# Attention layers of a graph network: neighbour sums with the weights stationary, and all logits made on VectorE

## The chip, the cores and the metric

The kernel runs on one core of a Trainium2 chip. The time is device microseconds of one execution, lower is better. TensorE's clock has two levels, 1.2 and 2.4 GHz; the profile gives the granted clock as a share of the higher one.

## The reference

Four graph layers over 3125 nodes and 103125 edges (x is 3125 x 96), each added to x and normalised. The change concerns the first, which is three graph attention layers one after the other, of four heads each:

```python
h = (x @ W).reshape(N, H, C)
alpha_s = jnp.einsum('nhc,hc->nh', h, a_src)
alpha_d = jnp.einsum('nhc,hc->nh', h, a_dst)
e = jax.nn.leaky_relu(alpha_s[src] + alpha_d[dst], NEG_SLOPE)
m = jax.ops.segment_max(e, dst, num_segments=N)
ex = jnp.exp(e - m[dst])
den = jax.ops.segment_sum(ex, dst, num_segments=N)
msg = h[src] * (ex / (den[dst] + 1e-16))[:, :, None]
out = jax.ops.segment_sum(msg, dst, num_segments=N).reshape(N, H * C) + b
```

followed by a relu. The other three layers (sum pooling with an MLP, dot-product attention over the edges, messages with edge features and an MLP) are left as they are.

## The kernel before

The nodes are cut into 25 tiles of 128. The attention is done densely: a table in DRAM, `log_counts`, holds for each pair of nodes the logarithm of the number of edges between them (a very negative number where there is none), and a logit of destination row and source column is that entry plus a bias of the row and a clamped term of the column. `gat_attend` (L832) does one layer.

**Loops.** The destination tiles stand in 7 blocks of 3 or 4 tiles (`BLOCK_TILES`). A block is done in 12 runs: three chunks of source tiles (9, 8 and 8) by four heads. A run has one unit per source tile, so a block has 100 units and a layer 700. For each unit TensorE transposes the logits of the block's tiles (L1287, one 128x128 matmul per tile) into one bank of `psE`, ScalarE takes the exponential (L1181) into `prob`, and after every four units TensorE multiplies by the values `hx` into `psO` (L1271, `values`).

**Logits.** They are made per run, two runs ahead, in three rotating buffers `logit` (`AHEAD`, `L_BUFS`). A buffer comes free when TensorE has transposed the last unit of the run three before. There are two ways. For the third and fourth tile of a block (`ADDED`), VectorE writes the clamped term (`clamp`, L1068: one instruction of two scalar operations on `src_row`), and GpSimd issues a DMA that adds the table's rows to it in SBUF (`add_masks`, L991). For the first two tiles (the kept ones), SP loads the table's rows into `mask` (L977, four buffers, each used by four heads), ScalarE adds the row's bias (`add_bias`, L1158, in front of units 1 and 5), and VectorE adds the clamped term of the column (`finish_logit`, L1077: a three-operand instruction, two of them tensors).

**Column terms.** The bias of a row needs the highest source term among its neighbours. It is found through sums of powers: `sum_tops` (L1235) multiplies the neighbour table `joins` (fp8, loaded tile by tile into two buffers `joined`, L971) by `weight` (bf16), with the table's tile stationary and the 128 weight columns moving, 25 matmuls per destination tile into `psX`. These stand in TensorE's queue among the units, three behind each unit from run 3 of the block before on. `columns` (L1043) on VectorE takes the exponents out of the sums and works out `dst_bias` and `low_bias`, nine steps that each wait for the one before, after run 8. `psX` is shared with the turning of a block's output (`turn_output`, L1253, in run 1 of the next block; `output`, L1079, on VectorE).

**GpSimd's second job.** Between the adding DMAs GpSimd scatters edge rows for a later layer: `edge_scatter` (L771), 247 indirect DMAs of 128 rows in a layer (L823), with list loads and copies for every 13. They are dealt out over the runs: after issuing the adding DMAs of run r+2 GpSimd does the scatters up to `steps_done(r)`, some three per run.

**Order.** Each engine's program is unrolled in this order; SP's loads are sorted by the unit in which their buffer is expected to come free. In layers 1 and 2 the layer starts with its projection, and the rows of source terms are spread over the partitions by TensorE (`spread_row`, L1209) and kept by ScalarE (L1138).

## Time and profile before

| | us |
|---|---|
| median of 3 runs | 5889.93 (5848.05 to 5898.68) |
| the profiled execution | 5884.58, of it the span 5882.6 |
| main loop of attention layer 0, 1, 2 | 650.5, 691.4, 649.0 |
| busy in the span: TensorE, VectorE, ScalarE, GpSimd | 3576.3, 3120.9, 2624.6, 3881.5 |

The main loop is the stretch from the first transposes of logits to the last block's end; the three together are a third of the span. Engines work side by side, so busy times don't add up to the span. In the rows below, a line is named by its number in the kernel, PE is TensorE, PEld its weight loads, DVE VectorE, ACT ScalarE and POOL GpSimd. A wait is put down to the engine that ended it; "issue" is time in which the engine waited for nothing that the profile shows.

### The profile page before, as it was taken

The numbers are of one execution on the slowest core, as the hardware profiler recorded it, in microseconds if no ns is written. First come the engines' busy times: TensorE is split into PE (matmuls) and PEld (weight loads), VectorE is DVE, ScalarE is ACT, GpSimd is POOL, SyncE is SP. The second block draws the span as 40 slices with busy tenths as digits, with TensorE's granted clock in tenths as the row PEclk, the third lists the DMA queues.
The fourth block names the chain that finished last, engine by engine and source line by source line (L and its number), as shares of the span: only waits on it lengthen the run. The fifth ranks groups of instructions, "written<-read, shape, count | busy, mean of one in ns | idle before, by whom it ended". The sixth has DMA issues, their size and how long they took to land. (4 is left out here: it accounts for less than half of the span.)

```text
span 5882.6 us, 68109 instructions
## 1 busy us (share of the span) xinstructions
PE 3576.3 (61%) x25247; PEld 2239.5 (38%) x25248; DVE 3120.9 (53%) x3383; ACT 2624.6 (45%) x4143; POOL 3881.5 (66%) x3309
## 2 busy tenths in 40 slices
PE   3212122221034799988999989997867781677764
PEld 2211111111034455555555455554433330455542
DVE  4545555554289555545555255555579992333323
ACT  1000000000033788878988589894059891222211
POOL 2888888888883677657877277773020787777772
PEclk7555555555566899999999599998989995777765
DMA  7222222222299799748997279975542342332222
GB/s 297 20 19 19 18 20 6 1 1 9 0 310 338 167 198 191 155 100 177 193 192 151 63 156 203 188 156 146 184 165 79 108 130 75 108 81 76 73 52 24
DMA packets 426907, 683.75 MB, mean 116 GB/s; under 512 B 177394, under 2 KB 272113, under 8 KB 422484
## 3 DMA queue, kind: packets, MB, share of 16 engines
q0 software_dynamic: 236096, 287.22, 32.5%
q1 hardware_dynamic: 172148, 350.48, 17.4%
q10 hardware_dynamic: 18336, 41.70, 2.1%
q8 instruction: 204, 3.34, 0.2%
q14 instruction: 123, 1.01, 0.1%
HBM read 540.73 MB, written 138.43 MB: 115 GB/s over the span
## 5 line engine op out<-in xcount | busy, mean ns | idle before, releaser
L331 POOL DMA_INDIRECT counts<-plcell_add,plcell_slot x806 | 1253.9, 1556 | 367.5 <-issue 223.8
L1710 POOL DMA_INDIRECT emxg<-xtab,emsrc x856 | 947.6, 1107 | 452.5 <-issue 259.3
L715 ACT ACT_TABLE_LOAD x1 | 1.3, 1283 | 1595.8 <-PE mtps L703 1595.8
L378 PE MATMUL plpsR<-plpiece,plbefore 128*128 128x500 bf16 (+1 forms) x81 | 47.1, 582 | 822.0 <-DVE plranked L508 808.7
L1287 PE MATMUL ga1psE<-ident,ga1logit 128*128 128x128 f32 (+1 forms) x2500 | 431.8, 301 | 47.6 <-DMA ga1logit<-log_counts 21.2
L423 DVE TENSOR_REDUCE plnlow<-plsame 128x13 f32<-128x1664 bf16 x62 | 117.0, 1888 | 647.8 <-DMA counts<-plcell_add,plcell_slot 647.7
L1794 PE MATMUL dotbanks<-emmsg,emsame 128*128 128x96 f32 x1712 | 314.5, 343 | 238.3 <-DVE emsame L1974 230.9
L1181 ACT ACTIVATE ga1prob<-ga1psE,ga1src_fifth 128x512 f32<-128x512 f32 (+2 forms) x700 | 405.2, 661 | 119.0 <-PE ga1psE L1287 116.3
L1181 ACT ACTIVATE ga0prob<-ga0psE,ga0src_fifth 128x512 f32<-128x512 f32 (+2 forms) x700 | 404.4, 666 | 82.2 <-PE ga0psE L1287 78.5
L1181 ACT ACTIVATE ga2prob<-ga2psE,ga2src_fifth 128x512 f32<-128x512 f32 (+2 forms) x700 | 404.6, 666 | 77.8 <-PE ga2psE L1287 73.3
L1287 PE MATMUL ga0psE<-ident,ga0logit 128*128 128x128 f32 (+1 forms) x2500 | 403.3, 288 | 52.5 <-DMA ga0logit<-log_counts 22.8
L1794 PEld LDWEIGHTS dotbanks<-emmsg,emsame 128*128 128x128 f32 x1712 | 285.0, 249 | 386.2 <-issue 384.5
L1287 PE MATMUL ga2psE<-ident,ga2logit 128*128 128x128 f32 (+1 forms) x2500 | 403.4, 288 | 46.9 <-DMA ga2logit<-log_counts 23.4
L1287 PEld LDWEIGHTS ga1psE<-ident,ga1logit 128*128 128x128 f32 (+1 forms) x2500 | 283.3, 149 | 288.5 <-issue 161.4
L1077 DVE SCALAR_TENSOR_TENSOR ga1logit<-src_row,ga1least,ga1logit 128x1024 f32<-128x1024 f32 (+1 forms) x168 | 223.3, 1333 | 310.5 <-ACT ga1logit L1158 310.4
L1077 DVE SCALAR_TENSOR_TENSOR ga2logit<-src_row,ga2least,ga2logit 128x1024 f32<-128x1024 f32 (+1 forms) x168 | 223.2, 1333 | 286.0 <-ACT ga2logit L1158 286.0
L1077 DVE SCALAR_TENSOR_TENSOR ga0logit<-src_row,ga0least,ga0logit 128x1024 f32<-128x1024 f32 (+1 forms) x168 | 223.8, 1336 | 284.4 <-ACT ga0logit L1158 284.4
L1287 PEld LDWEIGHTS ga0psE<-ident,ga0logit 128*128 128x128 f32 (+1 forms) x2500 | 271.6, 143 | 264.6 <-issue 154.1
L1287 PEld LDWEIGHTS ga2psE<-ident,ga2logit 128*128 128x128 f32 (+1 forms) x2500 | 271.7, 143 | 258.6 <-issue 157.4
L1889 ACT ACTIVATE emmsg<-emmsg 128x384 f32<-128x384 f32 x214 | 111.9, 523 | 569.2 <-DVE emmsg L1989 567.2
L823 POOL DMA_INDIRECT sorted_edges<-ga2sstage,ga2sslot x247 | 307.3, 1244 | 74.6 <-issue 69.1
L823 POOL DMA_INDIRECT sorted_edges<-ga0sstage,ga0sslot x247 | 303.3, 1228 | 74.6 <-issue 69.1
(403 smaller groups left out, 8586.9 us busy)
## 6 DMA issues: line engine op xcount, KB each, us to landing
ga0logit<-log_counts POOLq DMA_DIRECT2D x88, 512.0 KB, 7.3
ga1logit<-log_counts POOLq DMA_DIRECT2D x88, 512.0 KB, 7.6
ga2logit<-log_counts POOLq DMA_DIRECT2D x88, 512.0 KB, 7.8
counts<-plzeros SPq DMA_DIRECT2D x32, 1250.0 KB
mthalf<-counts SPq DMA_DIRECT2D x50, 800.0 KB
log_counts<-mtlogs SPq DMA_DIRECT2D x25, 1600.0 KB
ginhalf<-counts SPq DMA_DIRECT2D x50, 800.0 KB
dotlogs<-log_counts ACTq DMA_DIRECT2D x25, 1600.0 KB
```

Of the source, the lines that this page charges most:

```text
L331: nc.gpsimd.indirect_dma_start(counts[w][:, :], bass.IndirectOffsetOnAxis(ap=cell_slot[:, g % 2, j:j + 1], axis=0), cell_add[:, g % 2, j:j ...
L378: nc.tensor.matmul(psR[:, f // RANK_BANK, 0:k * BINS], before[:], piece[:, n % 2, f:f + k, :].rearrange("p t b -> p (t b)"), start=True, s ...
L423: step(nc.vector.reduce_sum(nlow[:], same[:], axis=AX.X))
L715: nc.scalar.activation(logs[:, n % OUTS, q, :], ps[:, u % 3, 0:BW], ACT.Ln, bias=tiny[:, 0:1], scale=math.e).then_inc(log_made, 1)
L823: nc.gpsimd.indirect_dma_start(edges["sorted"][:, :], bass.IndirectOffsetOnAxis(ap=slot[:, m, t:t + 1], axis=0), stage[:, k, t, :], None). ...
L1077: nc.vector.scalar_tensor_tensor(part, src_row[:, h, first:first + width], least[:, block_first[j] + q, h:h + 1], part, ALU.max, ALU.add). ...
L1181: nc.scalar.activation(prob[:, u % P_BUFS, 0:width], psE[:, u % E_BUFS, 0:width], ACT.Exp, bias=src_fifth[:, tile(r, t), h:h + 1]).then_in ...
L1287: last = nc.tensor.transpose(psE[:, u % E_BUFS, q * P:q * P + rows], logit[0:rows, r % L_BUFS, q, t * P:(t + 1) * P], ident[0:rows, 0:rows])
L1710: nc.gpsimd.indirect_dma_start(xg[:, h, t, :], None, xtab[:, :], bass.IndirectOffsetOnAxis(ap=src[:, g, t:t + 1], axis=0)).then_inc(gather ...
L1794: last = nc.tensor.matmul(flat_a[:, bass.ds(lo, D)], same[:, v % M_BUFS, t, :], msg[:, v % M_BUFS, t, :], start=False, stop=(v == CHUNKS - ...
L1889: nc.scalar.activation(msg[:, v % M_BUFS, :, :], msg[:, v % M_BUFS, :, :], ACT.Relu).then_inc(msg_ready, 1)
```

## The change

- The neighbour sums swap their operands: `weight` is stationary and two joined tiles (256 columns) move, so that a block takes two passes of 25 matmuls (the second has one or two tiles), two behind each unit: the first pass from run 3 on, the second from 25 units later. The sums come out with nodes in columns.
- VectorE takes the exponents out in this form (`powers`, two steps: a shift into integers and a copy into floats), TensorE transposes them back (`turn_powers`), and `columns` goes on with eight steps. In the first block the second pass stands behind the rest of the spread rows.
- ScalarE's `add_bias` is gone. For the kept tiles VectorE writes the clamped term as for the added ones (`clamp_kept`) and then adds the mask (`finish_logit`, an addition of two tensors).
- VectorE's order in a run is now: clamps of the added tiles, of the kept tiles, additions, and only then the output or the columns. SP's mask loads wait for VectorE's additions, and the join loads for the passes.

Semaphore names and the waits that only follow from these points are left out:

```diff
         ADDED = (2, 3)
-        BIAS_AT = (1, 5)
+        MASK_FREE_AT = (3, 5)
         P_BUFS = 8
...
         OUT = 5
-        COLS = 9
-        TOP_RUN, TOP_PER_UNIT = 3, 3
+        COLS = 8
+        TOP_RUN, POWER_RUN, TOP_TURN = 3, 7, (8, 3)
+        TOP_PER_UNIT, SECOND_PASS = 2, 25
+        PASS_UNITS = -(-NT // TOP_PER_UNIT)
         J_BUFS = 2
...
         join_tiles = [(j, q) for j in range(BLOCKS) for q in range(BLOCK_TILES[j])]
-        for g in range(len(join_tiles)):
-            j, q = join_tiles[max(g - J_BUFS, 0)]
-            when = first_unit[(j - 1) * RUNS + TOP_RUN] + (q + 1) * NT // TOP_PER_UNIT + 1 if j else -1 + g / 100
-            loads.append((when, 0, ("join", g, max(g - J_BUFS + 1, 0))))
+        join_uses = lambda j, q: sum(other % J_BUFS == q % J_BUFS for other in (o for i, o in join_tiles if (i, o) < (j, q)))
+        for j, q in join_tiles:
+            if q >= J_BUFS:
+                when = first_unit[(j - 1) * RUNS + TOP_RUN] + PASS_UNITS + 1 if j else -1 + J_BUFS / 100
+            elif j >= 2:
+                when = first_unit[(j - 2) * RUNS + TOP_RUN] + SECOND_PASS + PASS_UNITS + 1
+            else:
+                when = j * 1.5 - 1
+            loads.append((when + q / 100, 0, ("join", j, q)))
         for n, (j, c, q) in enumerate(mask_uses):
...
                 i = kept_tiles(oj).index(oq)
-                loads.append((first_unit[max(r - AHEAD, 0)] + BIAS_AT[i], 1, ("mask", j, c, q, act_count[r] + i + 1)))
+                loads.append((first_unit[max(r - AHEAD, 0)] + MASK_FREE_AT[i], 1, ("mask", j, c, q, kept_count[r] + i + 1)))
         loads.sort(key=lambda l: l[:2])
...
                     if load[0] == "join":
-                        _, g, free = load
-                        wait(sp, top_summed, free)
-                        sp.dma_start(joined[:, g % J_BUFS, :, :], joins[:, g, :, :]).then_inc(join_loaded[g % J_BUFS], 16)
+                        _, j, q = load
+                        wait(sp, top_summed, 2 * j + q // J_BUFS)
+                        sp.dma_start(joined[:, q % J_BUFS, :, :], joins[:, block_first[j] + q, :, :]).then_inc(join_loaded[q % J_BUFS], 16)
                     else:
                         _, j, c, q, free = load
-                        wait(sp, act_biased, free)
+                        wait(sp, logit_ready, free)
                         k, _ = mask_slot(j * RUNS + c * HEADS, q)
...
 
+                def powers(j):
+
+                    nt = BLOCK_TILES[j]
+                    dve.wait_ge(top_summed, 2 * j + 2)
+                    wait(dve, col_steps, COLS * j)
+                    nc.vector.tensor_scalar(power[:, 0:nt, :], psX[:, 0:nt * P].bitcast(i32).rearrange("p (q w) -> p q w", w=P), 23, None,
+                                            ALU.logical_shift_right).then_inc(power_steps, 1)
+                    dve.wait_ge(power_steps, j + 1)
+                    nc.vector.tensor_copy(score[:, 0:nt, :], power[:, 0:nt, :]).then_inc(power_made, 1)
+
                 def columns(j):
 
                     nt = BLOCK_TILES[j]
-                    dve.wait_ge(top_summed, block_first[j] + nt)
+                    dve.wait_ge(power_turned, j + 1)
                     step = Chain(dve, col_steps, j * COLS)
                     tiles = slice(block_first[j], block_first[j] + nt)
                     sums = psX[:].rearrange("p (q w) -> p q w", w=HEADS * WINDOWS)[:, 0:nt, :]
-                    step(nc.vector.tensor_scalar(power[:, 0:nt, :], sums.bitcast(i32), 23, None, ALU.logical_shift_right))
                     found = power[:, 0:nt, :].bitcast(f32)
-                    step(nc.vector.scalar_tensor_tensor(score[:, 0:nt, :], power[:, 0:nt, :], PER_POWER,
+                    step(nc.vector.scalar_tensor_tensor(score[:, 0:nt, :], sums, PER_POWER,
                                                         window_top[:].rearrange("p h w -> p (h w)").unsqueeze(1).to_broadcast([P, nt, HEADS * WINDOWS]), ALU.mult, ALU.add))
-                    step(nc.vector.tensor_scalar(found, power[:, 0:nt, :], -0.5, FAR, ALU.add, ALU.mult))
+                    step(nc.vector.tensor_scalar(found, sums, -0.5, FAR, ALU.add, ALU.mult))
                     step(nc.vector.tensor_tensor(score[:, 0:nt, :], score[:, 0:nt, :], found, ALU.min))
...
 
-                def finish_logit(r, q):
+                def clamp_kept(r, q):
 
                     j, c, h = runs[r]
                     first, width = RUN_FIRST[c] * P, RUN_TILES[c] * P
-                    dve.wait_ge(act_biased, act_count[r] + kept_tiles(j).index(q) + 1)
+                    if r >= L_BUFS:
+                        dve.wait_ge(turned, run_end(r - L_BUFS))
+                    nc.vector.tensor_scalar(logit[:, r % L_BUFS, q, 0:width], src_row[:, h, first:first + width], dst_bias[:, j % 2, q, h:h + 1],
+                                            low_bias[:, j % 2, q, h:h + 1], ALU.add, ALU.max).then_inc(kept_clamped, 1)
+
+                def finish_logit(r, q):
+
+                    j, c, h = runs[r]
+                    width = RUN_TILES[c] * P
+                    k, uses = mask_slot(r, q)
+                    dve.wait_ge(kept_clamped, kept_count[r] + kept_tiles(j).index(q) + 1)
+                    dve.wait_ge(mask_loaded[k], 16 * (uses + 1))
                     part = logit[:, r % L_BUFS, q, 0:width]
-                    nc.vector.scalar_tensor_tensor(part, src_row[:, h, first:first + width], least[:, block_first[j] + q, h:h + 1], part, ALU.max, ALU.add).then_inc(logit_ready, 1)
+                    nc.vector.tensor_tensor(part, part, mask[:, k, 0:width], ALU.add).then_inc(logit_ready, 1)
 
...
                 weights_in_windows()
+                powers(0)
                 columns(0)
                 if project:
                     dve.wait_ge(row_kept, HALF_ROWS)
                 for r in range(AHEAD):
                     for q in added_tiles(0):
                         clamp(r, q)
+                    for q in kept_tiles(0):
+                        clamp_kept(r, q)
                     for q in kept_tiles(0):
...
                             clamp(r + AHEAD, q)
-                    for i in range(MOST + 1):
-                        if ahead is not None and i < len(kept_tiles(ahead)):
-                            finish_logit(r + AHEAD, kept_tiles(ahead)[i])
-                        if run == 2 and j and i == 1:
-                            output(j - 1)
+                        for q in kept_tiles(ahead):
+                            clamp_kept(r + AHEAD, q)
+                        for q in kept_tiles(ahead):
+                            finish_logit(r + AHEAD, q)
+                    if run == 2 and j:
+                        output(j - 1)
+                    if run == POWER_RUN and j + 1 < BLOCKS:
+                        powers(j + 1)
                     if run == RUNS - EARLY - 1 and j + 1 < BLOCKS:
...
 
-                def add_bias(r, q):
-
-                    j, c, h = runs[r]
-                    width = RUN_TILES[c] * P
-                    k, uses = mask_slot(r, q)
-                    act.wait_ge(col_steps, COLS * (j + 1))
-                    if r >= L_BUFS:
-                        act.wait_ge(turned, run_end(r - L_BUFS))
-                    act.wait_ge(mask_loaded[k], 16 * (uses + 1))
-                    nc.scalar.activation(logit[:, r % L_BUFS, q, 0:width], mask[:, k, 0:width], ACT.Identity, bias=dst_bias[:, j % 2, q, h:h + 1]).then_inc(act_biased, 1)
-
                 def keep_output(r):
...
 
-                for r in range(AHEAD):
-                    for q in kept_tiles(0):
-                        add_bias(r, q)
                 for u, (r, t) in enumerate(units):
                     j, c, h = runs[r]
-                    if r + AHEAD < len(runs):
-                        for at, q in zip(BIAS_AT, kept_tiles(runs[r + AHEAD][0])):
-                            if t == at:
-                                add_bias(r + AHEAD, q)
                     act.wait_ge(turned, u + 1)
...
 
-                    q, s = divmod(n, NT)
-                    g = block_first[j] + q
+                    second, s = divmod(n, NT)
+                    tiles = range(J_BUFS, BLOCK_TILES[j]) if second else range(J_BUFS)
                     if n == 0:
                         wait(pe, col_steps, COLS * j)
                         wait(pe, out_steps, OUT * (j - 1))
                     if s == 0:
-                        pe.wait_ge(join_loaded[g % J_BUFS], 16 * (g // J_BUFS + 1))
-                    last = nc.tensor.matmul(psX[:, q * P:(q + 1) * P], joined[:, g % J_BUFS, s, :], weight[:, s, :], start=(n == 0), stop=(s == NT - 1), skip_group_check=True)
+                        for q in tiles:
+                            pe.wait_ge(join_loaded[q % J_BUFS], 16 * (join_uses(j, q) + 1))
+                    last = nc.tensor.matmul(psX[:, tiles[0] * P:(tiles[-1] + 1) * P], weight[:, s, :], joined[:, 0:len(tiles), s, :],
+                                            start=(s == 0), stop=(s == NT - 1), skip_group_check=True)
                     if s == NT - 1:
                         last.then_inc(top_summed, 1)
 
-                for n in range(BLOCK_TILES[0] * NT):
+                def turn_powers(j):
+
+                    pe.wait_ge(power_made, j + 1)
+                    for q in range(BLOCK_TILES[j]):
+                        last = nc.tensor.transpose(psX[:, q * P:(q + 1) * P], score[:, q, :], ident[:])
+                    last.then_inc(power_turned, 1)
+
+                for n in range(NT):
                     sum_tops(0, n)
                 if project:
                     for n in range(HALF_ROWS + HEADS, len(row_chunks)):
                         spread_row(n)
+                for n in range(NT, 2 * NT):
+                    sum_tops(0, n)
+                turn_powers(0)
 
...
                             turn_output(j - 1)
-                        if r % RUNS >= TOP_RUN and j + 1 < BLOCKS:
-                            passed = (u - first_unit[j * RUNS + TOP_RUN]) * TOP_PER_UNIT
-                            for n in range(passed, min(passed + TOP_PER_UNIT, BLOCK_TILES[j + 1] * NT)):
-                                sum_tops(j + 1, n)
+                        passed = u - first_unit[j * RUNS + TOP_RUN]
+                        for pass_at in (0, SECOND_PASS):
+                            for s in range((passed - pass_at) * TOP_PER_UNIT, (passed - pass_at + 1) * TOP_PER_UNIT):
+                                if 0 <= s < NT and j + 1 < BLOCKS:
+                                    sum_tops(j + 1, s + (NT if pass_at else 0))
+                        if (r % RUNS, t) == TOP_TURN and j + 1 < BLOCKS:
+                            turn_powers(j + 1)
                     if u >= LAG:
```

## Rows read from the trace of the kernel before

**Rows 1.** Windows: length, busy (instructions) of PE, PEld, DVE, ACT, POOL; clock, DMA share, GB/s.

```profile
1939.50:2590.00 650.50, 601.09 (x4626) 357.64 (x4626) 348.88 (x379) 570.24 (x892) 490.74 (x492) 0.97 0.83 169
2644.60:3336.00 691.40, 640.76 (x4618) 369.26 (x4618) 352.18 (x381) 572.44 (x892) 486.47 (x493) 0.90 0.78 159
...
2025.30:2424.40 399.10, 370.62 (x2898) 226.45 (x2896) 218.66 (x245) 350.56 (x513) 298.61 (x302) 0.97 0.93 191
...
2511.20:2589.00 77.80, 76.91 (x521) 40.36 (x521) 35.98 (x36) 69.07 (x125) 63.50 (x61) 1.00 0.57 105
...
3215.10:3336.30 121.20, 120.41 (x522) 53.04 (x521) 36.31 (x36) 70.47 (x125) 54.34 (x59) 0.54 0.36 67
```

**Rows 2.** Groups by line and shape, layer 0: busy, mean ns | idle before.

```profile
L823 POOL DMA_INDIRECT sorted_edges<-ga0sstage,ga0sslot x247 | 303.3, 1228 | 74.6 <-issue 69.1 <-POOL ga0sstage L820 5.4
...
L1077 DVE SCALAR_TENSOR_TENSOR ga0logit<-src_row,ga0least,ga0logit 128x1024 f32<-128x1024 f32 x112 | 143.5, 1285 | 163.3 <-ACT ga0logit L1158 163.3
L1158 ACT ACTIVATE ga0logit<-ga0mask,ga0dst_bias 128x1024 f32<-128x1024 f32 x112 | 130.6, 1166 | 0.0
...
L1068 DVE TENSOR_SCALAR ga0logit<-src_row,ga0dst_bias,ga0low_bias 128x1024 f32<-128x1024 f32 x88 | 69.0, 814 | 2.6 <-PE ga0psE L1287 2.2
```

**Rows 3.** Waits in layer 0: us in total, times, longest.

```profile
DVE ga0logit L1077 <- ACT ga0logit L1158: 284.0, 142, 8.4
...
POOL ga0logit L991 <- DVE ga0logit L1068: 80.8, 27, 7.5
ACT ga0prob L1181 <- PE ga0psE L1287: 78.5, 63, 6.2
```

**Rows 4.** Waits of GpSimd in layer 0's four-tile blocks (2025.3 to 2424.4).

```profile
POOL ga0logit L991 <- DVE ga0logit L1068: 55.9, 19, 6.9
```

**Rows 5.** Timeline of TensorE: start, us, instructions; two stretches of layer 0.

```profile
2059.01 1.06 PE L1271 MATMUL ga0psO<-ga0prob,hx 128*32 128x512 f32 x8
...
2060.49 0.33 PE L1235 MATMUL ga0psX<-ga0weight,ga0joined 128*128 128x128 bf16 x3
2060.66 0.61 PE L1287 MATMUL ga0psE<-ident,ga0logit 128*128 128x128 f32 x4
...
2062.59 1.06 PE L1271 MATMUL ga0psO<-ga0prob,hx 128*32 128x512 f32 x8
...
2234.51 3.66 PE L1253 MATMUL ga0psX<-ga0fold,ga0o_sb 128*128 128x32 f32 x32
```

**Rows 6.** Timelines of VectorE and GpSimd around 2226 us in layer 0.

```profile
2225.37 1.42 DVE L1077 SCALAR_TENSOR_TENSOR ga0logit<-src_row,ga0least,ga0logit 128x1152 f32<-128x1152 f32 x1 [3.65 <-ACT ga0logit L1158]
2226.71 1.67 DVE L1068 TENSOR_SCALAR ga0logit<-src_row,ga0dst_bias,ga0low_bias 128x1152 f32<-128x1152 f32 x2
...
2225.80 1.92 POOL L823 DMA_INDIRECT sorted_edges<-ga0sstage,ga0sslot  x1 [0.28 <-POOL ga0sstage L820]
...
2239.45 1.01 POOL L823 DMA_INDIRECT sorted_edges<-ga0sstage,ga0sslot  x1 [0.30 <-issue]
```

**Rows 7.** Scatters: layer 0's four-tile blocks; layer 1's last block.

```profile
L823 POOL DMA_INDIRECT sorted_edges<-ga0sstage,ga0sslot x142 | 175.9, 1239 | 42.7 <-issue 39.6 <-POOL ga0sstage L820 3.1
...
L823 POOL DMA_INDIRECT sorted_edges<-ga1sstage,ga1sslot x39 | 39.8, 1020 | 11.8 <-issue 10.9 <-POOL ga1sstage L820 0.8
```

**Rows 8.** An addition of two tensors on VectorE, later in the kernel.

```profile
L1905 DVE TENSOR_TENSOR x<-x,dotmean 128x960 f32<-128x960 f32 x1 | 1.2, 1159 | 0.0
```

**Rows 9.** Timeline at the start of layer 1.

```profile
2625.69 2.95 PE L1235 MATMUL ga1psX<-ga1weight,ga1joined 128*128 128x128 bf16 x50 [0.95 <-issue]
...
2631.76 8.28 PE L1209 MATMUL ga1psO<-ga1prob,wext 96*128 96x400 f32 x24
2632.04 0.56 DVE L1050 TENSOR_SCALAR ga1power<-ga1psX 128x384 int32<-128x384 int32 x1 [8.96 <-PE ga1psX L1235]
...
2635.62 0.88 DVE L1068 TENSOR_SCALAR ga1logit<-src_row,ga1dst_bias,ga1low_bias 128x1152 f32<-128x1152 f32 x1
...
2644.56 2.67 PE L1287 MATMUL ga1psE<-ident,ga1logit 128*128 128x128 f32 x12 [4.52 <-DVE ga1logit L1077]
```

17 lines of the change are left out of this document (9 added, 8 removed).

## Prediction

> **What bounds the kernel now.** The change lies inside the three attention layers, so I read those stretches. First the windows of the main loops [rows 1]: 650.5 us in layer 0 and 691.4 in layer 1; layer 2 repeats layer 0. In layer 0 TensorE is busy for 601.1 us, ScalarE for 570.2, GpSimd for 490.7, VectorE for 348.9, and the DMA engines for 0.83 of it. Four resources stand near the length of the loop, so unloading one of them gives only what the next one allows. Layer 1 is longer for a reason of its own: its last block, 121.2 us against 77.8 in layer 0, ran at a granted clock of 0.54, near the lower level of 1.2 GHz. Those 43 us I leave where they are.
>
> Then the groups by line [rows 2] and the waits [rows 3]. 168 of ScalarE's 892 instructions are bias additions (1166 ns at 1024 columns, a little more at 1152; some 200 us together), and VectorE sat idle for 284.0 us behind them. ScalarE sets the pace of the ordinary runs, though it too waited 78.5 us for TensorE.
>
> The view that decides is GpSimd's. It issues the adding DMAs (L991) and between them, in lockstep with the runs, 247 scatters per layer (L823, 1228 ns each, 303.3 us). Only 80.8 us of its idle time is ended by another engine, VectorE's clamps [rows 3]; the rest are steps of 0.3 us between its own instructions [rows 6]. So GpSimd's own work fills 650.5 − 80.8 = 569.7 us, and it gates the loop: the adding DMAs of run r+2 stand in its queue behind the scatters of run r−1, and TensorE can't start a run before they have landed. Layers 1 and 2 are alike, the slow block aside. **A layer can't fall below about 569 us, whatever ScalarE is spared**, and to that only if the scatters keep their price.
>
> **The change, part by part.**
>
> *Bias additions leave ScalarE.* 168 of them, some 200 us of 570 per layer; the 370 left are far from any bound. What it is worth is set by the next limit.
>
> *VectorE makes the kept logits.* 168 more clamps per layer at 814 ns (L1068 [rows 2]; a little more at 1152 columns): +141 us. The 168 three-operand instructions (1285 ns) become additions of two tensors. That shape isn't in the trace; the nearest row is the addition of 960 columns, 1159 ns [rows 8], from which I estimate 1.23 us at 1024, −10 us for all (bounds 1.16 and 1.285: at most 20 us, on an engine with room). Splitting the exponent step adds under 1 us a block. VectorE goes from 349 to about 484 us, 0.79 of the 614 that come out below: not the bound.
>
> *What is queued behind it.* In a run of four tiles VectorE now does four clamps and two additions, 4 x 0.81 + 2 x 1.23 = 5.7 us, and then the next run's clamps, for which GpSimd waits. Such a run takes 399.1 / 48 = 8.3 us and can't come below GpSimd's 7.2 (86 / 12, below), so the clamps still start when TensorE lets a buffer go; only behind the next block's columns and the last block's output do they come late, once a block, as now.
>
> *The neighbour sums.* As many columns move as before; 625 matmuls become 350. Three sums hold TensorE for 2060.66 − 2060.49 = 0.17 us [rows 5], all of a four-tile block's some 6 us now and after. The transposes back add one group like the 0.61 us at 2060.66. I take 0, with 1 us a block either way.
>
> *New waits.* TensorE waits for the power copies in front of the transposes back, and every later transpose stands behind that; VectorE waits for those transposes before the columns, with all its clamps behind. The copies come one run after the second pass, so I cost both at nothing; without that cover it is some 2 us a block. The mask loads now wait for VectorE's additions in SP's queue, where the joins stand too; the second pass's loads have 12 units, some 10 us, to land, in front of a wait of TensorE.
>
> *TensorE's need.* Four units with sums take 2062.59 − 2059.01 = 3.58 us [rows 5], so 100 units take 89.5; less 0.17 for the two thirds without sums (−11), plus 3.7 for turning the output and some 4 for the lone ninth units: about 86 for a four-tile block. GpSimd needs (399.1 − 55.9) / 4 = 85.8 [rows 1, 4]. They would be level if the scatters kept their price.
>
> *The scatters' price.* I think they don't. In the four-tile blocks VectorE is busy 218.7 of 399.1 us (0.55) and a scatter takes 1239 ns; in layer 1's slow last block it is busy 36.3 of 121.2 (0.30), and a scatter takes 1020 [rows 1, 7]. One by one [rows 6]: the scatter at 2225.80 starts inside a VectorE instruction and takes 1.92 us; that at 2239.45, with VectorE idle, 1.01. The change raises VectorE's share to 0.79. Bounds: 1.23 (no more than now, as what is added are the shorter clamps) and 1.45 (the line through the two shares, carried on). I take 1.35, halfway, the nearer row being that at 0.55: +0.12 x 247 = 30 us per layer.
>
> *What remains of waiting.* Of GpSimd's 81 us I leave 15: the turning of the output still stops TensorE for 3.7 us a block, and GpSimd can't always be late enough to hide it. A loop comes to 569 + 30 + 15 = **614 us, a gain of 36, 108 in the three layers.**
>
> *The start of a layer.* Here the change costs. In layers 1 and 2 the second pass stands behind the spread rows: 8.3 us of L1209 [rows 9], then 25 sums (a third of 0.17 each, 1.4), the shift and the copy (twice 0.56), the transposes back (0.6), and one column step less (−0.6). The first 50 sums, now in front of the rows, ended at 2628.64, some 3 us before the rows began. The columns, at 2632.04 now, would begin near 2640. From the first clamp to TensorE's first transposes it takes 2644.56 − 2635.62 = 8.9 us, of which ScalarE's queue made about 1: +7 each. In layer 0 no rows are spread, but the third tile's load waits for the whole first pass: +3. Together **−17**.
>
> **Sum.** 108 − 17 = 91. The profiled execution took 5884.6 us (a span of 5882.6 and 2 around it): 5884.6 − 91 = 5794. It lies 5 under the median of the runs, so for a median I say **5799**, 1.5% less. About 1% is what a measurement of this kernel can tell from no change: three runs spread over 51 us.
>
> **Rivals.** *(a) The scatters keep their price*, because the added collisions are with short clamps. Then 569 + 15 = 584: 66 x 3 − 17 = 181 less, 5709. Chance 0.15.
>
> *(b) The gain is eaten.* Scatters at 1.45: 569 + 54 + 15 = 638; 12 x 3 − 17 = 19 less, 5871. For it: the last block of layer 0 takes 77.8 us, of which GpSimd is busy for 63.5 [rows 1] and steps for 39 x 0.3 = 12; there nothing can be won, and dearer scatters make it longer. Chance 0.2.
>
> *(c) Slower: GpSimd starved.* VectorE runs six instructions in a row, and a scatter that starts in one waits for its end. From a mean of 1.47 us on (a loop of 644, the 6 us gained in each eaten by the starts) the change loses. At 1.6: 569 + 91 + 10 = 670, −20 x 3 − 17 = −77, 5967. Against it: where GpSimd is late, VectorE waits and leaves it room. Chance 0.1.
>
> *(d) Slower: VectorE is held too.* If clamps and additions had to wait for scatters as scatters do for them, 300 + 168 instructions would each pay half a scatter (0.5 us) at GpSimd's share of 0.75: 176 us on VectorE's 484, a loop of 660, −10 x 3 − 17 = −47, 5937. Against it: of the two clamps at 2226.71 the first lies in the scatter that runs until 2227.72, and they took 1.67 us [rows 6], no more than twice 0.81. Chance 0.05. The Trainium skill, SBUF — State Buffer, section "SBUF: two separate sides", gives this rule: the two engines share a port pair as an exclusive lock, and the second to come is blocked for the whole of the first's instruction. By that rule the change would be slower; the trace agrees with it for the scatters, not for the clamps.
>
> The forecast has 0.5, and lies between 5740 and 5870.
>
> **Range.** From (a) to the near half of (c) and (d), which also takes in (b) with one more last block at the lower clock (5871 + 43): 5705 to 5915. Faster by over 1% (under 5831): (a) and three quarters of the forecast, 0.53. Slower by over 1%: (c) and (d), 0.15. Within 1%: 0.32.
>
> **What the profile would show.** ScalarE at 0.6 of the loops, VectorE near 0.8, no wait of VectorE for ScalarE; GpSimd's wait for clamps down from 80 to some 15 us a layer; TensorE waiting for the adding DMAs instead; scatters near 1.35 us; four-tile blocks near 93 us, the last blocks of layers 0 and 2 at 78 to 83; the first transposes of layers 1 and 2 some 7 us later. I am wrong if the scatters' mean is far from 1.35, if TensorE waits at the power copies or the second pass's loads, or if the DMA engines, busy for 0.93 of the four-tile blocks [rows 1], delay the adding DMAs further.

## The result, and the profile after

The changed kernel takes 5947.8 us in the median of 11 runs (5910.2 to 5968.5), the kernel before 5882.6: a ratio of **1.0127, interval 1.0099 to 1.0155**. It is slower, by 65 us, where 91 less were forecast; the time lies outside the range. The profiled execution took 5910.2 us (a span of 5908.2), the fastest of the eleven, and 25.6 more than the profiled execution before. The other ten have no trace, so the account below is that of the mildest run.

Windows of the kernel after: the loops of layers 0, 1 and 2, then layer 0's first block, its four-tile blocks and its last block; the columns are those of [rows 1].

```profile
1940.80:2602.60 661.80, 603.07 (x4388) 368.36 (x4386) 463.20 (x550) 418.81 (x727) 552.70 (x492) 0.92 0.80 166
2664.80:3343.10 678.30, 611.59 (x4388) 374.76 (x4386) 462.08 (x549) 417.65 (x727) 555.50 (x492) 0.91 0.78 162
3405.30:4073.60 668.30, 601.42 (x4388) 368.12 (x4386) 461.63 (x550) 417.97 (x727) 546.91 (x489) 0.92 0.79 164
...
1941.00:2034.80 93.80, 73.29 (x549) 45.02 (x548) 70.78 (x79) 53.79 (x103) 80.43 (x70) 0.90 0.70 148
2034.80:2429.40 394.60, 364.14 (x2736) 232.41 (x2735) 284.32 (x344) 259.00 (x417) 334.33 (x302) 0.95 0.92 193
...
2514.60:2602.80 88.20, 87.61 (x521) 43.24 (x520) 47.18 (x53) 52.47 (x104) 67.07 (x63) 0.85 0.50 93
```

ScalarE fell from 570 to 419 us of a loop, and TensorE's work is the same; but GpSimd rose from 491 to 553. The four-tile blocks of layer 0 gained 4.5 us in all (399.1 before [rows 1]); those of layers 1 and 2 lost 7.8 and 5.5 (403.4 against 395.6 us, 399.2 against 393.7). In layer 0 the last block went from 77.8 to 88.2 us, the first from 84.9 to 93.8, and the mean clock fell from 0.97 to 0.92.

Groups by line and shape, layer 0 after:

```profile
L823 POOL DMA_INDIRECT sorted_edges<-ga0sstage,ga0sslot x247 | 337.4, 1366 | 74.5 <-issue 69.1 <-POOL ga0sstage L820 5.4
L999 POOL DMA_DIRECT2D ga0logit<-log_counts x130 | 138.8, 1236 | 35.3 <-DVE ga0logit L1085 33.4 <-issue 1.5
L1105 DVE TENSOR_TENSOR ga0logit<-ga0logit,ga0mask 128x1024 f32<-128x1024 f32 x112 | 132.9, 1226 | 0.0
L1094 DVE TENSOR_SCALAR ga0logit<-src_row,ga0dst_bias,ga0low_bias 128x1024 f32<-128x1024 f32 x112 | 87.0, 817 | 0.0
...
L819 POOL COPY ga0sstage<-ga0sfeat 128x416 f32<-128x416 f32 x19 | 21.5, 1131 | 0.0
```

Waits in layer 0 after (us in total, times, longest):

```profile
ACT ga0prob L1197 <- PE ga0psE L1315: 261.9, 233, 24.5
DVE ga0logit L1085 <- PE ga0psE L1315: 178.6, 63, 15.8
...
PE ga0psE L1315 <- issue: 49.5, 23, 6.8
POOL ga0logit L999 <- DVE ga0logit L1085: 33.4, 13, 7.6
```

VectorE's wait for ScalarE (284.0 us, [rows 3]) is gone; VectorE and ScalarE now wait for TensorE, and TensorE stands 49.5 us at the starts of runs. GpSimd waits only 33.4 us for the clamps: **the rest of the loop, 661.8 − 33.4 = 628 us, is its own work** (569.7 before by the same sum). Timelines of the kernel after, of VectorE, GpSimd and TensorE:

```profile
2045.61 2.62 DVE L1105 TENSOR_TENSOR ga0logit<-ga0logit,ga0mask 128x1152 f32<-128x1152 f32 x2
...
2047.02 2.14 POOL L823 DMA_INDIRECT sorted_edges<-ga0sstage,ga0sslot  x1 [0.30 <-issue]
...
2060.22 1.58 DVE L1085 TENSOR_SCALAR ga0logit<-src_row,ga0dst_bias,ga0low_bias 128x1024 f32<-128x1024 f32 x2 [0.74 <-PE ga0psE L1315]
...
2060.35 0.96 POOL L823 DMA_INDIRECT sorted_edges<-ga0sstage,ga0sslot  x1 [0.31 <-issue]
...
2130.18 1.92 POOL L999 DMA_DIRECT2D ga0logit<-log_counts  x2
...
2139.08 1.08 PE L1315 MATMUL ga0psE<-ident,ga0logit 128*128 128x128 f32 x4 [4.46 <-issue]
2139.97 6.87 PE L1281 MATMUL ga0psX<-ga0fold,ga0o_sb 128*128 128x32 f32 x32
```

The scatter that starts inside the pair of additions (2047.02) takes 2.14 us, ending 0.93 after them; the one beside clamps (2060.35) takes 0.96. Two adding DMAs are issued at 2130.18; TensorE, in front of a run, stands 4.46 us until 2139.08. The profile doesn't name what it waits for; by the order of the program it is these two DMAs. The granted clock from 2138.2 to 2146.8 is 0.50, the level of 1.2 GHz, and the turning of the output takes 6.87 us in it (3.66 before [rows 5]).

The start of layer 1 (TensorE's timeline): from layer 0's last exponential (2602.8) to the first transposes are 61.2 us, before 2644.56 − 2589.0 = 55.6 [rows 1, 9].

```profile
2641.66 8.23 PE L1225 MATMUL ga1psO<-ga1prob,wext 96*128 96x400 f32 x24
2649.72 1.56 PE L1252 MATMUL ga1psX<-ga1joined,ga1weight 128*128 128x128 fp8e4 x25
2652.40 0.55 PE L1261 MATMUL ga1psX<-ident,ga1score 128*128 128x128 f32 x3 [1.12 <-DVE ga1score L1059]
2663.97 2.37 PE L1315 MATMUL ga1psE<-ident,ga1logit 128*128 128x128 f32 x10 [11.02 <-DMA ga1logit<-log_counts]
```

### The profile page after: what moved, and what is told of

Same layout as the page of the kernel before. It is cut to its first block and busy times, and to the rows that moved or that the text cites. A ratio compares the mean times of both kernels' runs of the same rounds, so it can differ in the third digit from the quotient of the medians.

```text
span 5908.2 us, 66678 instructions
## 1 busy us (share of the span) xinstructions
PE 3556.8 (60%) x24497; PEld 2265.9 (38%) x24498; DVE 3467.6 (59%) x3908; ACT 2151.2 (36%) x3639; POOL 4057.4 (69%) x3309
## 3 DMA queue, kind: packets, MB, share of 16 engines
q14 instruction: 124, 1.02, 0.1%
## 5 line engine op out<-in xcount | busy, mean ns | idle before, releaser
L1315 PE MATMUL ga1psE<-ident,ga1logit 128*128 128x128 f32 (+1 forms) x2500 | 393.2, 293 | 76.8 <-issue 47.9
L1315 PE MATMUL ga2psE<-ident,ga2logit 128*128 128x128 f32 (+1 forms) x2500 | 388.6, 290 | 77.1 <-issue 61.0
L1315 PE MATMUL ga0psE<-ident,ga0logit 128*128 128x128 f32 (+1 forms) x2500 | 391.4, 292 | 68.8 <-issue 49.5
L1315 PEld LDWEIGHTS ga0psE<-ident,ga0logit 128*128 128x128 f32 (+1 forms) x2500 | 289.0, 147 | 267.5 <-ACT ga0prob L1197 147.7
L1315 PEld LDWEIGHTS ga2psE<-ident,ga2logit 128*128 128x128 f32 (+1 forms) x2500 | 286.0, 146 | 274.5 <-ACT ga2prob L1197 146.3
L823 POOL DMA_INDIRECT sorted_edges<-ga1sstage,ga1sslot x247 | 339.3, 1374 | 74.5 <-issue 69.1
L823 POOL DMA_INDIRECT sorted_edges<-ga0sstage,ga0sslot x247 | 337.4, 1366 | 74.5 <-issue 69.1
L823 POOL DMA_INDIRECT sorted_edges<-ga2sstage,ga2sslot x247 | 337.1, 1365 | 74.5 <-issue 69.0
L2020 DVE TENSOR_TENSOR emmsg<-dotbanks,emxg 128x384 f32<-128x384 f32 x150 | 83.7, 558 | 427.1 <-DMA emxg<-xtab,emsrc 420.8
L1756 PE MATMUL dotbanks<-dotq_T,dotk_T 32*128 32x320 f32 x2000 | 276.5, 483 | 70.5 <-ACT dotwork L1876 62.2
## 6 DMA issues: line engine op xcount, KB each, us to landing
mthalf<-counts SPq DMA_DIRECT2D x50, 800.0 KB, 11.2
```

Of the source, the lines that this page charges most:

```text
L823: nc.gpsimd.indirect_dma_start(edges["sorted"][:, :], bass.IndirectOffsetOnAxis(ap=slot[:, m, t:t + 1], axis=0), stage[:, k, t, :], None). ...
L1315: last = nc.tensor.transpose(psE[:, u % E_BUFS, q * P:q * P + rows], logit[0:rows, r % L_BUFS, q, t * P:(t + 1) * P], ident[0:rows, 0:rows])
L1756: last = nc.tensor.matmul(psS[:, n % S_BUFS, e, 0:HW], heads_T["k"][rows, s * P:(s + 1) * P], heads_T["q"][rows, cols], start=True, stop=T ...
L2020: nc.vector.tensor_tensor(msg[:, v % M_BUFS, :, :].rearrange("p t d -> p (t d)"), ps_m[:, v % 2, 0:CT * D], rows_of.rearrange("p t d -> p ...
```

## The experiments

The ratios below are to the kernel before, run beside each; their intervals stand in brackets.

**Theory 1** (G in the first expectations): GpSimd gates the changed loops, since VectorE's new work makes its instructions dearer. **Rivals:** the sums' new form; the DMA engines, busy 0.92 of the four-tile blocks; TensorE's clock, which falls at the turning of a block's output.

**One half of the change at a time.** Sums alone: ScalarE's `add_bias` and VectorE's old `finish_logit` put back.

> Undoes half of the change: the sums keep the new form (weights stationary, two joined tiles moving, powers turned back), ScalarE's bias additions and VectorE's three-operand finish are back. Theory G (GpSimd: the busier VectorE makes GpSimd's instructions dearer, its adding DMAs come late, TensorE stands at run starts and its clock falls): the loops stay as before at 645 to 655 us, with only the later layer starts added, so within 0.5% of the kernel before, and the scatters keep 1.23 us. Theory S (the sums: the second pass, the wait for the powers, fewer sums to keep the clock up): this kernel carries the whole loss, 1 to 1.5% slower than before.

Logits alone, with the old sums:

> The other half alone: VectorE makes the kept logits without ScalarE, the sums stay as before. Theory G: it carries the loss, ratio 1.005 to 1.015 against before, scatters near 1.37 us and adding DMAs near 1.24 us as in the changed kernel, GpSimd's own work some 628 us per layer. Theory S: faster than before by 1% or more, since ScalarE is relieved and nothing else is late.

Sums alone: 1.0009 (0.9972 to 1.0046). Logits alone: 1.0067 (1.0031 to 1.0104), scatters at 1358 ns in layer 0 (sums alone 1248). The sums by themselves cost and give nothing that shows; GpSimd's dearer instructions come with the logits. The two halves together are 1.0076 against 1.0127 for the whole: some 30 us stand in neither, with intervals about as wide.

**Without scatters.** In both kernels:

```
-                nc.gpsimd.indirect_dma_start(edges["sorted"]...
+                if tag == "mts":
+                    nc.gpsimd.indirect_dma_start(edges["sorted"]...
```

> The changed kernel without the 247 scatters of edge rows in each attention layer (left out; their list loads and copies stay, so the last graph layer sums fewer edges). Theory G: GpSimd's work falls from 628 to some 220 us per layer, the loops fall to what TensorE needs, 560 to 580 us, so 5650 or less; TensorE no longer waits 50 us per loop for the adding DMAs. Theory O (VectorE's order: clamps behind additions, columns and output at the block's seam make the DMAs late): the loops stay above 630.

> The kernel before without the same scatters (left out likewise). Theory G: ScalarE still sets the pace, loops 610 to 640 us, so it gains clearly less than the changed kernel does, and without scatters the change is worth 2 to 3%. Theory O or S: it gains as much as the changed kernel or more.

The wholes (1.0227 and 1.0311) tell nothing: without these edge rows the rest of the execution behind the loops takes 2111 and 2107 us, where the kernel before takes 1840. Windows of layer 0's four-tile blocks and last block in the changed kernel without scatters, then of the four-tile blocks in the kernel before without them:

```profile
2021.70:2384.50 362.80, 352.42 (x2737) 224.62 (x2736) 281.48 (x345) 256.98 (x417) 132.00 (x160) 0.98 0.95 205
...
2458.30:2585.40 127.10, 126.58 (x521) 56.60 (x521) 47.31 (x54) 53.28 (x104) 15.59 (x18) 0.50 0.31 56
```

```profile
2015.10:2405.70 390.60, 367.32 (x2897) 224.60 (x2895) 218.03 (x245) 349.75 (x513) 115.46 (x159) 0.99 0.90 190
```

So ScalarE's relief is real, 362.8 against 390.6 us, once the scatters are away; and the kernel before had only 8.5 us to gain from GpSimd there (6 and 5 in layers 1 and 2): ScalarE's chain set its blocks. The loops as wholes came out otherwise than expected: 646, 637 and 608 us in the changed kernel, where 560 to 580 were, and 649, 635 and 636 in the kernel before, where the change was to be worth 2 to 3%. The first six blocks of a loop are 516 to 522 us against 556 to 558; but the last blocks took 127, 121 and 86 us in the changed kernel, TensorE busy throughout and in two of them at 1.2 GHz nearly all the time. There the lower clock took back part of what the other blocks had gained.

**VectorE's extra work alone.** The kernel before, in each run and for each kept tile:

```
+    nc.vector.tensor_scalar(to, src_row[:, hh, part:part + size], dst_bias[...], low_bias[...], ALU.add, ALU.max)
```

> The kernel before with extra work for VectorE alone: for every kept tile also the clamp that the change gives to VectorE, but written to scratch that nobody reads (pieces of 384 or 512 columns); ScalarE's bias additions, the finishing operation and all waits of others stay. Theory 1 (VectorE's load by itself makes GpSimd's instructions dearer): the scatter's mean rises from 1.23 to 1.33 to 1.40 us, the adding DMA's from 1.08 to about 1.2, the loops by 10 to 25 us each, the whole by 30 to 75 us. Rival (the dearer scatters come from the finishing addition that now reads two tiles, logits and mask, or from the new order of waits): the scatter stays under 1.27 us and the time within 0.5% of the kernel before.

> The kernel before with VectorE's extra clamps and without the scatters in the attention loops (those edges are missing from the output, and the last graph stage takes another time, so the loops are compared, not the whole). Without scatters and without extra clamps the loops were 649, 635 and 636 us. If the extra clamps cost time only through GpSimd's dearer instructions, these loops are within 8 us of that; if VectorE's own later finishing costs it, they are 15 to 35 us longer, as with scatters (676 and 684 against 648 and 648).

With scatters: 1.0168 (1.0125 to 1.0210), more than forecast, the scatter's mean 1342 ns, adding DMAs 1133. Without them there is no loss: loops of 636, 635 and 639 us, against 649, 635 and 636 of the kernel before without scatters. Windows of layer 0's loop, first with scatters, then without:

```profile
1936.10:2612.30 676.20, 616.57 (x4615) 367.76 (x4614) 512.66 (x757) 570.86 (x891) 530.02 (x492) 0.94 0.78 162
```

```profile
1937.40:2573.90 636.50, 597.67 (x4615) 355.68 (x4613) 506.88 (x758) 569.65 (x891) 209.37 (x245) 0.98 0.80 166
```

The extra clamps cost time only with the scatters there. But a scatter is work for GpSimd and packets for the DMA engines.

**The DMA engines.** Adding DMAs of half the columns (`0:width // 2`); mask loads of 128 columns from the second block on.

> The changed kernel, but the adding DMAs move only the first half of each run's columns (the counts of the other half are not added, so the output lacks them): GpSimd issues the same instructions, the DMA engines move some 6.4 of about 19 MB of a four-tile block less. If the DMA engines hold the four-tile blocks, the four of a layer fall from 395 to 350 to 368 us, their DMA share from 0.92 to under 0.75, and the whole is 80 to 130 us under the changed kernel. If GpSimd's time holds them, they stay at 385 to 400 us; something between is what the earlier landing alone gives.

> The changed kernel, but from the second third of a layer's second block on SyncE's mask loads bring only 128 columns (the other columns keep the counts of an earlier tile, so the output is that of other counts): some 2.8 of about 19 MB of a four-tile block less for the DMA engines, nothing else changed; the third to fifth blocks are compared (301, 305 and 299 us in the three layers). If the DMA engines hold them: 265 to 285 us. If GpSimd's time holds them: 290 to 306 us, within 0.5% of the changed kernel's whole.

1.0165 (1.0089 to 1.0242) and 1.0181 (1.0085 to 1.0276): nothing won. Window of the four-tile blocks with half adding DMAs:

```profile
2032.60:2432.10 399.50, 365.86 (x2735) 233.81 (x2734) 284.31 (x345) 257.88 (x416) 340.01 (x300) 0.94 0.63 127
```

At a DMA share of 0.63 the blocks take 399.5 us, in layers 1 and 2 402.9 and 411.1. With small masks the third to fifth took 294, 302 and 298. The DMA engines are not what holds them.

**The turning and the clock.** The turning spread over four units of run 1; and made with a quarter of the instructions:

```
+    last = nc.tensor.matmul(psT[:, q, :, :], o_sb[:, 0, q * P:(q + 1) * P], fold[:].unsqueeze(1).to_broadcast([P, HEADS, VW]), ...)
```

> The changed kernel, but the turning of a block's output (32 small matmuls at one place in run 1) is spread: four products of one tile after the units 0, 2, 4 and 6 of run 1. If the block of small matmuls is what lets TensorE's clock fall, time at half clock goes from 101 to 128 us a loop to under 60, the last block of a layer from 88 to 78 us, and the whole is 30 to 60 us under the changed kernel. If the wait for the adding DMAs ahead of it is what lets the clock fall, or the clock follows from GpSimd's pace alone, half clock stays over 90 us and the time within 0.4%.

> The changed kernel, but the turning of a block's output (all blocks but a layer's last) makes one product of 128 columns for a tile, from the first head's rows, in place of four products of 32 columns, so the output there is that of the first head in all four places: a quarter of TensorE's instructions, the same columns. If these small products let the clock fall, TensorE is at half clock for under 60 us a loop (101 to 128 in the changed kernel), the last blocks are 78 to 80 us (88 to 95), and the whole is 30 to 60 us less. If what is late in front of them does it, half clock stays over 90 us and the time within 0.5%.

1.0161 (1.0114 to 1.0209) and 1.0112 (1.0081 to 1.0143). Layer 0's last block took 122.6 us with the turning spread, 87.8 with the lighter one, and the mean clock of the whole is 0.754 and 0.768 (the changed kernel 0.761). TensorE was at the lower clock for 196, 176 and 89 us of the three loops with the turning spread and for 79, 129 and 88 with the lighter one, against 102, 128 and 105 in the changed kernel. Neither comes under 60: the small products by themselves are not the cause.

**The edge lists off GpSimd.** Four DMAs for every 13 scatters, issued by SyncE or ScalarE (`eng.dma_start` for `pool.dma_start`, each list one list ahead):

> The changed kernel, but the edge lists of the attention loops (slot, ends, features: four DMAs for every 13 scatters) are issued by SyncE, not by GpSimd. In the changed kernel they take GpSimd some 62 us of a layer's 628. Theory 1 (GpSimd gates the loop, its dearer instructions let the adding DMAs land late and TensorE stands at run starts): GpSimd's work falls to some 566 us a layer, the four-tile blocks from 94 to 103 us fall to 88 to 94, the loops from 662, 678, 668 to 620 to 640, and the whole is 90 to 130 us under the changed kernel, so under the kernel before as well. Rival (the clock of TensorE, which falls at the turning of a block's output, is what eats the gain): the loops stay over 650, TensorE is at half clock for over 100 us of each, and the time is within 0.7% of the changed kernel.

> The kernel before with the same move of the edge lists to SyncE. Without any scatters its four-tile blocks were still 95 to 99 us, so here GpSimd isn't the last to come: Theory 1 (in the kernel before ScalarE's chain sets the block, GpSimd stands just beside it) expects loops of 635 to 648 against 648, 691, 648, and 10 to 60 us less in all. The reading in the prediction (GpSimd's own work gates the kernel before, ScalarE only adds its wait of 81 us) expects the whole 62 us of a layer back, some 150 to 190 us less in all.

> The changed kernel with the edge lists issued from ScalarE, whose queue carries no other DMA in these loops. With SyncE as the issuer the first blocks fell from 94 to 82 us, but lists, joined tiles and masks then stood in one queue, TensorE waited up to 10 us for a joined tile, and the third and fourth blocks rose to 105 to 120 us. Theory 1 (GpSimd's length of work holds the changed kernel): without that collision all four-tile blocks are 88 to 95 us, the loops 610 to 640 where the clock holds, and the whole 60 to 130 us under the changed kernel. Rival (the length of GpSimd's work doesn't hold it, only the point at which it takes up the adding DMAs after the clamps): loops over 650 and a time within 0.7% of the changed kernel.

> The kernel before with the edge lists issued from ScalarE. If ScalarE's chain (bias addition, VectorE's finishing behind it) sets the blocks there, the 76 DMA issues lengthen it: loops of 645 to 665, no gain or up to 1% slower. If GpSimd's own work gates it, as the prediction held, the 62 us a layer come back nearly whole: loops of 590 to 620.

1.0133, 1.0173, 1.0655 and 1.0685, none a gain. The timeline of ScalarE, lists by it in the changed kernel, shows why:

```profile
2050.69 0.35 ACTq L801 DMA_DIRECT2D ga0sslot<-edge_slot  x1
2051.07 0.45 ACTq L802 DMA_DIRECT2D ga0sends<-edge_ends  x1
2051.57 0.29 ACTq L806 DMA_DIRECT2D ga0sfeat<-in_edge_attr_dram  x1
2051.89 11.16 ACTq L809 DMA_DIRECT2D ga0sfeat<-in_edge_attr_dram  x1
2063.15 1.27 ACT L1219 ACTIVATE ga0prob<-ga0psE,ga0src_fifth 128x512 f32<-128x512 f32 x2 [11.78 <-issue]
```

I took the fourth DMA, a single row, to be at fault and left it with GpSimd:

> The changed kernel with three of the four DMAs of an edge list (slot, ends, features of 127 partitions) issued by SyncE; the single row of features, whose issue held SyncE 13 to 29 us, stays with GpSimd. GpSimd's work in a layer falls by some 47 us to about 580. Theory 1 (the length of GpSimd's work holds the changed kernel): first blocks 82 to 86 us, four-tile blocks 90 to 96, loops 620 to 645, and the whole 40 to 110 us under the changed kernel. Rival (the clock, or the point at which GpSimd takes up the adding DMAs): loops over 655, the whole within 0.5% of the changed kernel.

> The kernel before with the same three DMAs of a list on SyncE. GpSimd's own work falls from 570 to about 525 us a layer. If ScalarE's chain sets the blocks of the kernel before (they were 95 to 99 us without any scatters), the loops are 635 to 648 and the whole 0 to 40 us less. If GpSimd's own work gates it, as the prediction held, the loops are 600 to 615 and the whole 110 to 140 us less.

> The change's neighbour sums alone (ScalarE's bias additions stay) with the three DMAs of a list on SyncE. Sums alone were level with the kernel before; so the same is expected here as of the kernel before with three lists on SyncE, 5 us of TensorE's wait at the start of a layer apart: 0 to 40 us less than the kernel before if ScalarE's chain sets the blocks, 110 to 140 if GpSimd does.

1.0165, 1.0243 and 1.0173. The hold only moved to whatever came next in the queue, here a mask load (SyncE's timeline, the changed kernel with three lists by SyncE):

```profile
2055.34 0.77 SPq L807 DMA_DIRECT2D ga0sfeat<-in_edge_attr_dram  x1
2056.14 13.22 SPq L1022 DMA_DIRECT2D ga0mask<-log_counts  x1
```

TensorE then waited up to 12.9 us for a joined tile. GpSimd's own work fell to 596 us, and it only waited longer for the clamps (72.7 us). These seven runs tell what a list costs its issuer; what a shorter GpSimd alone would bring, they leave open.

**Half the dose.** Of a run's two kept tiles, one back to ScalarE:

```
+    if q == BY_SCALAR:
+        ...
+        dve.wait_ge(act_biased, r + 1)
+        nc.vector.scalar_tensor_tensor(part, src_row[...], least[...], part, ALU.max, ALU.add).then_inc(logit_ready, 1)
+        return
```

> The changed kernel with one of a run's two kept tiles given back to ScalarE (its bias addition, and VectorE's three-operand finishing), the other by VectorE as in the change. VectorE's work on a run is half way between the two kernels; so by Theory 1 the scatter's mean is 1.28 to 1.33 us, GpSimd's own time in a four-tile block some 89 us (85 before, 94 after), ScalarE's wait for a late TensorE and VectorE's wait for ScalarE are half gone, the four-tile blocks 92 to 98 us, half clock 50 to 90 us a loop, and the whole 5800 to 5880 us, at best 1% under the kernel before. Rival (GpSimd's price jumps with any clamp of a kept tile, or the last blocks' clock falls all the same): scatter over 1.34 us or last blocks of 88 us and more, the whole 5890 to 5950.

**5790.8 us, 0.9894 (0.9840 to 0.9948): 1.1% under the kernel before, where the changed kernel is 1.3% over it.** Windows of its three loops and of layer 0's four-tile blocks; its scatters and its wait for the clamps in layer 0:

```profile
1940.40:2559.20 618.80, 588.42 (x4387) 355.71 (x4385) 411.94 (x467) 492.98 (x809) 506.26 (x492) 0.97 0.85 177
2619.70:3244.50 624.80, 592.13 (x4388) 356.38 (x4386) 412.45 (x467) 493.21 (x809) 505.51 (x492) 0.96 0.84 176
3305.20:3930.60 625.40, 590.65 (x4387) 357.70 (x4385) 411.14 (x467) 493.20 (x809) 501.62 (x489) 0.96 0.84 175
2021.10:2405.20 384.10, 366.82 (x2737) 228.62 (x2735) 254.60 (x295) 303.59 (x464) 317.58 (x301) 0.96 0.94 199
```

```profile
L823 POOL DMA_INDIRECT sorted_edges<-ga0sstage,ga0sslot x247 | 300.7, 1217 | 74.6 <-issue 69.2 <-POOL ga0sstage L820 5.4
```

```profile
DVE ga0logit L1106 <- ACT ga0logit L1196: 9.3, 8, 4.0
...
POOL ga0logit L1000 <- DVE ga0logit L1086: 34.3, 19, 4.9
```

The four-tile blocks take 96 us each, as expected; the whole comes out 9 us under the expected 5800 to 5880, with loops of 619 to 625 us. The scatters did not rise half way: 1217 ns, lower than the 1.28 to 1.33 expected, and no more than before. One tile is enough to end VectorE's wait for ScalarE (9.3 us).

The same sum for all: a loop less GpSimd's wait for the clamps is GpSimd's own work, in us, layers 0, 1, 2:

| kernel | loops | waits | own work |
|---|---|---|---|
| before | 649, 691, 648 | 81, 118, 80 | 568, 573, 568 |
| sums alone | 646, 647, 655 | 70, 75, 86 | 576, 572, 569 |
| logits alone | 658, 670, 705 | 33, 42, 67 | 625, 627, 638 |
| after | 662, 678, 668 | 33, 48, 43 | 628, 631, 625 |
| extra clamps | 676, 709, 684 | 71, 90, 74 | 605, 619, 609 |
| one tile each | 619, 625, 625 | 34, 41, 45 | 585, 584, 581 |

One tile moved takes as much of the wait away as two, for 13 us of GpSimd's work on the mean in place of 58.

## Why the prediction was wrong

- **What gates.** Half right. The prediction had GpSimd gating the kernel before. Without scatters that kernel's four-tile blocks fell only to 390.6 us; ScalarE's chain set them, and GpSimd stood close beside it. In the changed kernel GpSimd does gate the four-tile blocks: without scatters 362.8, with them 394.6, and the DMA engines are ruled out. They came to 99, 101 and 100 us where 93 were forecast.
- **The scatters' price:** right in size, 1.37 against 1.35 us.
- **The step that failed is GpSimd's sum**, "569 + 30 + 15 = 614". It repriced the scatters and nothing else. The adding DMAs rose too, from 1076 to 1236 ns, the list's DMAs and copies with them (L819 from 843 to 1131 ns). In layer 0's busy time that is 34 us for the scatters, 13 for the adding DMAs and 16 for the lists and copies, some of it overlapping: own work rose by 58 us on the mean of the three layers, not 30. And the remaining wait is 41 us on the mean, not 15; of the 33.4 in layer 0, 16.7 lie in the four-tile blocks and 8.5 in the last. 569.5 + 58.5 + 41.5 = 669.5, the mean loop. Rival (b) had as large a rise, 54 us, all of it from scatters at 1.45; the loop is as long as (c)'s 670. Why a wait of 41 us is left is not shown.
- **Why the price rose** was half right: scatters do collide with VectorE, but "the line through the two shares" doesn't hold. VectorE is busy for 0.55 of layer 0's four-tile blocks before, for 0.66 (254.6 of 384.1) with one tile each, and the scatter is no dearer. I sorted the scatters of all four-tile blocks (the traces of GpSimd and VectorE, three layers, VectorE's instructions over 0.4 us) by what VectorE did in their first 0.9 us; mean us, and how many:

| kernel | VectorE idle | clamps alone | a two-tensor instruction |
|---|---|---|---|
| before | 1.02 (120) | 1.17 (43) | 1.37 (260) |
| after | 1.01 (117) | 1.16 (170) | **1.87 (139)** |
| one tile each | 1.01 (99) | 1.14 (150) | 1.48 (173) |
| extra clamps | 1.01 (87) | 1.30 (103) | 1.46 (238) |

  Before, the three-operand instructions came nearly all singly, each behind ScalarE; after, the two additions stand back to back (2.35 to 2.62 us). Of the 65 scatters under way when the first addition of a pair ended, 32 waited out the pair (3.23 us on the mean) and 33 ended inside the second (1.49). One of the 32, with the pair it met:

```profile
2093.40 2.35 DVE L1105 TENSOR_TENSOR ga0logit<-ga0logit,ga0mask 128x1024 f32<-128x1024 f32 x2
2093.21 3.39 POOL L823 DMA_INDIRECT sorted_edges<-ga0sstage,ga0sslot  x1 [0.30 <-issue]
```

  The extra clamps delay VectorE so that 22 pairs of three-operand instructions form (12 before), and 9 scatters waited out such a pair (3.15 us). But a pair is not enough by itself. With one tile each an addition and a three-operand instruction stand back to back 123 times (142 pairs after), and no scatter waited out both: 29 ended inside the second, 83 began in it, as this one:

```profile
2048.89 1.23 DVE L1111 TENSOR_TENSOR ga0logit<-ga0logit,ga0mask 128x1024 f32<-128x1024 f32 x1
2050.03 1.28 DVE L1106 SCALAR_TENSOR_TENSOR ga0logit<-src_row,ga0least,ga0logit 128x1024 f32<-128x1024 f32 x1
2050.18 2.05 POOL L823 DMA_INDIRECT sorted_edges<-ga0sstage,ga0sslot  x1 [0.30 <-issue]
```

  Whether the kind of pair or the moment at which the scatter meets it decides is open. By the Trainium skill, SBUF — State Buffer, section "SBUF: two separate sides", a VectorE instruction with two SBUF inputs and a GpSimd instruction that reads SBUF exclude each other, as do one in a mode that takes both ports and any GpSimd instruction: the one that starts second waits for the whole of the first. Where VectorE's two-tensor instruction holds the scatter, the trace agrees (1.87 us against 1.01). The scatter at 2093.21 began before the additions and waited for both all the same. The other way round, rival (d), it does not agree: VectorE's clamps took 817 ns as before (814 [rows 2]), and its additions 1226 with the scatters, 1217 without.
- **"There nothing can be won"** in the last blocks, and the 43 us left where they are: the last blocks took 88, 95 and 88 us, at a clock of 0.85, 0.77 and 0.85, where 78 to 83 were expected. TensorE is busy throughout (27.3 of 27.3 us in the stretch at the lower clock from 2523.8 on), so the lower clock is paid in full there. TensorE is at 1.2 GHz for 102 us of layer 0's loop, before for 42. I took the clock as given. In layer 1 that went the other way: its last block, 121.2 us before, took 95.1. The three last blocks together are 271.5 us after and 276.7 before, so in the two profiled executions they hide loss and add none: the other blocks are 26 us longer in the three layers, where 108 less were forecast for the loops.
- **The start of a layer:** right in sign, too high in size: 5.6 us in layer 1 and 3 in layer 2 (7 each forecast), under 1 in layer 0 (3). **The sums** at nothing, **the power copies** at nothing (TensorE's wait there is 1.12 us at the start of layer 1): right.
- **VectorE:** 463 us (484 forecast), not the bound; no wait for ScalarE: right.

Sum for the profiled executions: loops +21 (2008 against 1988, from each loop's first exponential to its last; the windows of [rows 1] are up to 2 us longer), starts +9, the rest of the kernel −5: +25.6. The median of after lies 38 us above its profiled run. Of what other runs do, the traces of near relatives give a hint only: with small masks and with the turning spread some stretches at the lower clock, begun in a last block, lasted 120 to 160 us, and these blocks took 122 to 128 us; so it was in layer 1 of the kernel before (126 us, a block of 121.2). **Open** stays why the clock comes back there after 27 us in one execution and after the block's end in another, and so what part of the 65 us is the clock's.

## What to carry to other kernels

Where several engines stand close to the length of a loop (here TensorE at 601, ScalarE at 570 and GpSimd's own work at 570 of 650 us), moving a whole stage from one to the next can overshoot, as it did here: try half of it, and read at each dose both the wait that ends and the own work of the engine that gates. Price a busier VectorE not by its share of the time but by what GpSimd's instructions meet, and look for those that wait out two VectorE instructions in a row. Reprice every instruction of the engine that gates (here adding DMAs, list DMAs and copies rose too), not only the commonest. A gate found by subtracting waits is not proved by it: the subtraction gave GpSimd for the kernel before, taking its scatters away gave ScalarE.

## What the runs showed of the hardware that I had not expected

- In SyncE's or ScalarE's queue, three small DMAs (128 rows of 52 and 104 bytes, 127 of 1.6 KB) were issued in 0.3 to 2.4 us each, but the DMA behind them held the issuing engine: 11.2 us on ScalarE, 13.2 and up to 29.5 on SyncE. GpSimd, before, issues such DMAs in 0.71 to 0.75 us each on the mean.
- An adding DMA's issue is not cheaper with half the columns (1.22 against 1.24 us in layer 0), and moving half the bytes did nothing for the loops (679, 668 and 690 us).
